# A third decoder layer's attention by four head pairs at a time, and its memory bank scored in turned form

## The chip, the cores and the metric

One core of one Trainium2 chip runs the whole program in one launch. The metric is the device time of a run in microseconds. Times of instructions and stretches come from one profiled execution, whose own time is given below beside the median of the runs.

## What is computed

The program is a decoder of four layers on `x` (16 sequences of 64 tokens, 256 features, so 1024 tokens). Each layer adds a cross attention, an attention of its own kind and a feed-forward part. The change touches two lines of the third layer, here with their functions cut to what matters:

```python
x = x + _L2_xattn_ref(_layernorm(x), ctx_1024, ctx_1024, mask_BxS2_bf0, Wq, bq, Wk, bk, Wv, bv, Wo, bo)
x = x + _L2_attn_ref(_layernorm(x), L2_attn_k, L2_attn_v)

def _L2_xattn_ref(query, key, value, mask, ...):     # 16 heads of 16 features
    q, k, v = heads of query @ Wq.T + bq, key @ Wk.T + bk, value @ Wv.T + bv
    scores = jnp.einsum('bhqd,bhkd->bhqk', q, k) / jnp.sqrt(DK)
    scores = jnp.where(mask[:, None, None, :], -1000000000.0, scores)
    ctx = jnp.einsum('bhqk,bhkd->bhqd', jax.nn.softmax(scores, axis=-1), v)
    return (heads of ctx side by side) @ Wo.T + bo

def _L2_attn_ref(q, k, v):                           # k, v: a bank of 2048 rows of 256
    scores = jnp.einsum('btd,nd->btn', q, k)
    norm = jnp.linalg.norm(scores, axis=-1, keepdims=True)
    gated = jax.nn.gelu(scores / norm * sqrt(2048), approximate=False)
    return jnp.einsum('btn,no->bto', gated, v)
```

Every sequence has a context of 256 rows (`ctx_1024`), the keys and values of the cross attention. All data are 32-bit floats.

## The kernel before

The program is written as blocks; within one, every engine has a function with its instructions in order, and semaphores (`S("...")`) tie the engines together. The third layer's two attentions are one such block: `e2_load` (the DMA queue of SyncE), `e2_pool` (GpSimd), `e2_vector` (VectorE), `e2_scalar` (ScalarE) and `e2_tensor` (TensorE), lines 2230 to 2627. Each engine executes its own list strictly in order; what decides the order of the work is therefore the order of the calls in these functions.

*Cross attention.* The tokens are eight tiles of 128, two sequences each. A unit is one tile and one pair of heads (`PAIRS` is 8, `UNITS_E` 64): its scores are 128 rows (two heads of 64 tokens) by 512 columns (two sequences of 256 keys), one PSUM bank. For a tile, `keys` and `values` on TensorE multiply the context with the two weights, in two halves each; ScalarE keeps the keys (line 2373), VectorE the values with their bias, in columns of 17 of which the last is one (lines 2287 to 2295). GpSimd spreads the queries so that each head has its own 16 rows (line 2270).

Then, per unit: `scores(u)` makes the scores of two units at once, each on 32 of the 128 rows of the array, every second unit (line 2491). `maximum` adds the mask (line 2306), takes the maximum of each row and negates it. `exps` on ScalarE writes the exponentials (line 2386). `turn` transposes them in four pieces (line 2501), ScalarE copies the result (line 2393), and `mix` multiplies it with the values (line 2515): tokens are the rows, 17 columns a head, and the column of ones gives the sum of the exponentials. After eight units VectorE's `divide` divides the tile's mix by these sums, `turn_o` transposes it, ScalarE keeps it, `project` multiplies it with `Wo`, and `add` adds it and the bias to `x` (line 2324). Bank 7 (`SIDE_E`) is shared by everything that is no score, turn or mix: keys, values, the turned output, the projection. Four banks hold scores, two hold turns, one the mix. TensorE's loop has `turn(u)`, `scores(u + 2)` for every second u, `mix(u - 1)`, and for the next tile keys at the units 0 and 1, values at 5 and 7, for the last tile `turn_o` at 2 and `project` at 3.

*The bank.* When all eight tiles are done, `x` is normalised again and turned. For each tile, `bank_scores` makes 4 x 512 scores with tokens as rows; ScalarE squares them with a running sum (the norm), VectorE makes the reciprocal norm by Newton steps (`rstd_of`, line 280), ScalarE applies Gelu with it as the scale, `turn_gated` transposes the 16 pieces (line 2575), ScalarE and VectorE copy them, and `bank_mix` multiplies them with the bank's values in 16 steps of one sum.

`product` (its matmul is line 347 in every trace row) is a sum over so many steps. `Banks` (line 641) remembers for each PSUM bank which semaphore says that its reader is done.

The first layer's cross attention, elsewhere in the program, is written with the forms that the change brings here: a mask and minimum in one instruction (`least`, line 792), exponentials with their sums (line 943), a reciprocal of the sums (line 798), GpSimd multiplying the exponentials with it before they are turned (line 1215), and a mix in turned form (line 1126).

Of the kernel before, what the change touches and what calls it, by code (L numbers as in the profile page):

```python
# [14 lines left out]
P = 128  # L15
# [174 lines left out]
def build(nc, ctx, dram, out):  # L190
# [2043 lines left out]
    CTXT, KT2 = ([work(DC, 512), work(DC, 512)] for _ in range(2))  # L2234
    GATED, GATED_T = (REGION[:, n * 2048:(n + 1) * 2048] for n in range(2))
    VALUES = [work(4, HEADS * DV), work(4, HEADS * DV)]
# [3 lines left out]
    XNE = work(TILES, D)  # L2240
    SM2, PR2, PT2 = ([work(512), work(512)] for _ in range(3))
    OO2, OT2 = ([work(D), work(D)] for _ in range(2))
    MAXES2, RECS_E = [work(2), work(2)], [work(HEADS), work(HEADS)]
    SQUARES, LENGTH = work(4), LANES[0]
    UNITS_E = TILES * PAIRS
    SCORES_E, TURNS_P, MIX_E, SIDE_E = [bank(n) for n in range(4)], [bank(4), bank(5)], bank(6), bank(7)
# [8 lines left out]
    def e2_pool(pool):  # L2255
        for n in range(2):
            nc.gpsimd.memset(VALUES[n], 1.0).then_inc(S("ones"), 1)
        pool.wait_ge(S("mask"), 16)
        for t in range(TILES):
            if t >= 2:  # L2260
                pool.wait_ge(S("l2x masked"), PAIRS * (t - 1))
            nc.gpsimd.tensor_scalar(KEYMASK[t % 2].rearrange("p b k -> p (b k)"), RAW_B[:, t, :], -1e9, None, ALU.mult)\
                .then_inc(S("l2x keymask"), 1)
            for blk in range(DC):
                pool.wait_ge(S("l2x q"), DC * (t // GROUP) + blk + 1)
                if t >= 2:
                    pool.wait_ge(S("l2x scores"), PAIRS * (t - 2) + 4 * (blk + 1))
                for b in range(2):
                    at = 8 * (2 * blk + b)
                    nc.gpsimd.tensor_tensor(  # L2270
                        QUERIES_APART[t % 2][:, at:at + 8, :],
                        QT2[:, blk, t * P + SEQ * b:t * P + SEQ * (b + 1)].unsqueeze(1).broadcast_to([P, 8, SEQ]),
                        K["headmask"].unsqueeze(2).broadcast_to([P, 8, SEQ]), ALU.mult).then_inc(S("l2x queries"), 1)

    def e2_vector(dve):
        c = Chain(dve, S("vector"))
        for t in range(TILES):
            c.go(nc.vector.bn_stats(AllTiles.bn[:, t, :], X[:, t, :]))

        def norm(g, tag):  # L2280
            group_rstd(c, g)
            for t in GROUPS_OF_TILES[g].tiles:
# [3 lines left out]
        def keep_values(t, b):  # L2286
            if b == 0:
                dve.wait_ge(S("ones"), t % 2 + 1)
                if t >= 2:
                    dve.wait_ge(S("l2x mixed"), PAIRS * (t - 1))  # L2290
            dve.wait_ge(S("l2x v"), 2 * t + b + 1)
            for k in range(2):
                nc.vector.tensor_tensor(
                    VALUES[t % 2][:, 2 * b + k, :].rearrange("p (h d) -> p h d", d=DV)[:, :, 0:DH],
                    SIDE_E[:, k * D:(k + 1) * D].rearrange("p (h d) -> p h d", d=DH),
                    E["l2x_bv"].rearrange("p (h d) -> p h d", d=DH), ALU.add).then_inc(S("l2x vs"), 1)

        def maximum(u):
            t = u // PAIRS
            if u % PAIRS == 0:  # L2300
                dve.wait_ge(S("l2x keymask"), t + 1)
            dve.wait_ge(S("l2x scores"), u + 1)
            if u >= 2:
                dve.wait_ge(S("l2x probs"), 2 * (u - 1))
            sm = SM2[u % 2].rearrange("p (b k) -> p b k", k=KEYS)
            nc.vector.tensor_tensor(sm, SCORES_E[u % 4].rearrange("p (b k) -> p b k", k=KEYS), KEYMASK[t % 2], ALU.add)\  # L2306
                .then_inc(S("l2x masked"), 1)
            dve.wait_ge(S("l2x masked"), u + 1)
            c.do(nc.vector.tensor_reduce(MAXES2[u % 2], sm, AX, ALU.max))
            nc.vector.tensor_scalar(MAXES2[u % 2], MAXES2[u % 2], -1.0, None, ALU.mult).then_inc(S("l2x max"), 1)  # L2310

        def divide(t):
            mixes = MIX_E[:, 0:HEADS * DV].rearrange("p (h d) -> p h d", d=DV)
            dve.wait_ge(S("l2x mixed"), PAIRS * (t + 1))
            c.do(nc.vector.reciprocal(RECS_E[t % 2].unsqueeze(2), mixes[:, :, DH:DV]))
            if t >= 2:
                dve.wait_ge(S("l2x o turned"), t - 1)
            nc.vector.tensor_tensor(OO2[t % 2].rearrange("p (h d) -> p h d", d=DH), mixes[:, :, 0:DH],
                                    RECS_E[t % 2].unsqueeze(2).broadcast_to([P, HEADS, DH]), ALU.mult)\
                .then_inc(S("l2x o"), 1)  # L2320
# [868 lines left out]
```

## Time and profile before

| | |
|---|---|
| runs, median of 3 | 1985.7 us (1981.61 to 1986.49) |
| the profiled execution's own time | 1983.16 us |
| its span | 1981.3 us |
| mean granted TensorE clock over the span | 0.853 |
| TensorE matmuls (PE) busy | 1486.6 us, 75% of the span |
| TensorE weight loads (PEld), beside PE | 1057.0 us, 53% |
| VectorE (DVE) busy | 780.6 us, 39% |
| ScalarE (ACT) busy | 570.9 us, 29% |
| GpSimd (POOL) busy | 267.0 us, 13% |

The span is the time from the first to the last instruction in the profile. An engine's busy time is the sum over the whole program, so that the shares are means over stages of different kinds; the third layer's two attentions lie at 905 to 1303 us. A granted clock of 1.00 means the full level of TensorE's clock, 2.4 GHz, and 0.50 the lower one, 1.2 GHz. PE's instructions overlap their weight loads and one another's ends, so the price of one is read from its start to the next one's start.

### The profile page before, as it was taken

To read this page: it belongs to the slowest core of one execution; us is meant where nothing else is said; L and a number is where in the kernel's file an instruction comes from. 1 tells how busy PE (TensorE), PEld (TensorE's weight loads), DVE (VectorE), ACT (ScalarE), POOL (GpSimd) and SP (SyncE) were. 2 spreads that over 40 slices of the span, in tenths; PEclk is the share of its full clock that TensorE was granted. 3 is DMA by queue.
4 is the path that set the end of the run, shared out by engine and by line. 5 is a ranking of instruction groups with operands and counts; after the bars stand their busy time and mean duration, and the time that the engine had idled before them with its cause. 6 is when DMAs were issued, how large, how long until landed. Compare 5 with 4: busy or idle time off the path is not lost. (4 is left out here: it accounts for less than half of the span.)

```text
span 1981.3 us, 23593 instructions
## 1 busy us (share of the span) xinstructions
PE 1486.6 (75%) x8677; PEld 1057.0 (53%) x8678; DVE 780.6 (39%) x2522; ACT 570.9 (29%) x1252; POOL 267.0 (13%) x272
## 2 busy tenths in 40 slices
PE   6999997339991886236999979954999937818993
PEld 3567765227771444122666656644887823416772
DVE  6752456721104547862455542240100035630102
ACT  2224763012110343241444434411222202202120
POOL 0002432030003142002122100002000032030003
PEclk9999999669995898657788869966999968858996
DMA  5120000543332300001000000005555412024342
GB/s 213 43 102 6 17 12 1 227 151 117 117 96 73 75 1 1 0 0 43 11 23 22 1 1 1 1 7 191 170 186 191 153 56 83 1 88 145 114 142 75
DMA packets 59651, 146.52 MB, mean 74 GB/s; under 512 B 16181, under 2 KB 40786, under 8 KB 50834
## 3 DMA queue, kind: packets, MB, share of 16 engines
q1 hardware_dynamic: 54930, 132.43, 19.6%
q0 software_dynamic: 4608, 12.59, 2.0%
q8 instruction: 70, 1.15, 0.2%
q14 instruction: 43, 0.35, 0.1%
HBM read 124.09 MB, written 20.89 MB: 73 GB/s over the span
## 5 line engine op out<-in xcount | busy, mean ns | idle before, releaser
L347 PE MATMUL PS<-work 128*128 128x256 f32 (+4 forms) x2248 | 520.2, 391 | 13.7 <-PEq L272 10.9
L347 PEld LDWEIGHTS PS<-work 128*128 128x128 f32 (+2 forms) x2248 | 407.4, 183 | 115.9 <-issue 27.1
L1553 ACT ACTIVATE work<-PS,work 128x256 f32<-128x256 f32 (+2 forms) x248 | 121.6, 490 | 374.9 <-PE PS L347 374.9
L347 PE MATMUL PS<-params,work 128*128 128x256 f32 (+1 forms) x616 | 152.6, 401 | 21.8 <-DVE X L1808 19.6
L347 PEld LDWEIGHTS PS<-params,work 128*128 128x128 f32 x616 | 116.1, 210 | 44.7 <-issue 24.5
L1571 DVE TENSOR_TENSOR work<-PS,work 128x256 f32<-128x256 f32 (+2 forms) x78 | 33.0, 423 | 255.0 <-PE PS L347 255.0
L1588 POOL DMA_INDIRECT work<-slots_out,work x48 | 45.5, 948 | 611.9 <-SPq L1584 426.5
L347 PE MATMUL PS<-XNT_all,params 128*128 128x512 f32 (+2 forms) x304 | 117.0, 540 | 8.8 <-DVE work L764 2.3
L1561 DVE COPY work<-PS 128x256 f32<-128x256 f32 (+2 forms) x56 | 22.3, 440 | 253.9 <-PE PS L1285 253.9
L1285 PE MATMUL PS<-constants,work 128*128 128x128 f32 x156 | 25.4, 286 | 103.7 <-DMA work<-slots_in 103.6
L1324 POOL DMA_INDIRECT slots_in<-XN_all,work x48 | 50.4, 1049 | 388.6 <-DVE work L1445 374.9
L1215 POOL TENSOR_TENSOR work<-work,recs 128x512 f32<-128x512 f32 x64 | 65.4, 1042 | 260.7 <-DVE recs L798 260.7
L565 PE MATMUL PS<-constants,XN_all 128*128 128x128 f32 x80 | 18.0, 417 | 89.5 <-DVE XN_all L556 89.5
L347 PEld LDWEIGHTS PS<-XNT_all,params 128*128 128x128 f32 (+1 forms) x304 | 46.9, 182 | 62.9 <-issue 48.4
L1285 PEld LDWEIGHTS PS<-constants,work 128*128 128x128 f32 x156 | 17.8, 147 | 117.1 <-DMA work<-slots_in 113.0
L792 DVE CUSTOM_DVE_ANT_0 work<-PS,work 128x256 f32<-128x256 f32 x128 | 46.7, 421 | 71.0 <-PE PS L1098 59.1
L943 ACT ACTIVATE work<-work,least 128x256 f32<-128x256 f32 x128 | 63.5, 498 | 36.1 <-DVE least L792 36.1
L565 PEld LDWEIGHTS PS<-constants,XN_all 128*128 128x128 f32 x80 | 16.0, 221 | 91.7 <-DVE XN_all L556 91.6
L2386 ACT ACTIVATE work<-work 128x256 f32<-128x256 f32 x128 | 58.1, 504 | 18.7 <-DVE work L2310 18.7
L2306 DVE TENSOR_TENSOR work<-PS,work 128x512 f32<-128x512 f32 x64 | 44.0, 688 | 48.1 <-PE PS L2491 48.1
L347 PE MATMUL PS<-params,XNT_all 128*128 128x512 f32 x128 | 59.5, 620 | 0.7 <-ACT XNT_all L2378 0.7
L2501 PE MATMUL PS<-constants,work 128*128 128x128 f32 x256 | 47.7, 318 | 15.8 <-ACT work L2386 15.8
(368 smaller groups left out, 2216.3 us busy)
## 6 DMA issues: line engine op xcount, KB each, us to landing
work<-l2f_experts SPq DMA_DIRECT2D x28, 1024.0 KB, 5.2
work<-l0f_experts SPq DMA_DIRECT2D x14, 1024.0 KB, 5.3
work<-l3f_experts SPq DMA_DIRECT2D x14, 1024.0 KB, 5.2
slots_out<-work SPq DMA_DIRECT2D x68, 128.0 KB
work<-ctxT SPq DMA_DIRECT2D x16, 512.0 KB, 7.9
work<-slots_in SPq DMA_DIRECT2D x62, 128.0 KB, 2.2
params<-params_e SPq DMA_DIRECT2D x1, 4354.0 KB, 31.7
XN_all<-ctx SPq DMA_DIRECT2D x8, 512.0 KB, 3.5
```

Source lines behind the costliest of these rows:

```text
L347: last = nc.tensor.matmul(out_, lhsT(i), rhs(i), start=(first and i == 0), stop=(last_ and i == n - 1))
L565: last = nc.tensor.transpose(PS[:, t % 4 * 512 + q * P:t % 4 * 512 + (q + 1) * P], XN_ALL[:, t, q * P:(q + 1) * P], ident)
L792: nc.vector.tensor_tensor_reduce(SM0[u % 4][:, 2 * r + b, :], bank(r)[:, cut], MASK0[t % 2][:, cut], -1.0, 3e38, ALU.add, ALU.min, LEAST0[ ...
L943: nc.scalar.activation(SM0[u % 4][:, n, :], SM0[u % 4][:, n, :], ACT.Exp, bias=LEAST0[u % 4][:, n:n + 1], scale=-1.0, accum_out=SUMS0[u % ...
L1215: nc.gpsimd.tensor_tensor(part, part, RECS0[u % 4][:, 2 * r:2 * r + 2].unsqueeze(2).broadcast_to([P, 2, KEYS]), ALU.mult).then_inc(S("prob ...
L1285: last = nc.tensor.transpose(TURNED[q][:, at:at + n], rows[0:n, u, q * P:(q + 1) * P], ident[0:n, 0:n])
L1324: nc.gpsimd.indirect_dma_start(slots_in[:, :], bass.IndirectOffsetOnAxis(ap=SLOT_TO[:, n:n + 1], axis=0), XN_ALL[:, n % TILES, :], None).t ...
L1553: nc.scalar.activation(HT[n % 2][:, j, :], PS[:, k % 4 * 512:k % 4 * 512 + size], ACT.Gelu, bias=B1[n % 2][:, j:j + 1]).then_inc(S("gelu"), 1)
L1588: nc.gpsimd.indirect_dma_start(FETCHED[:, n, :], None, slots_out[0:(blocks + 1) * size, :], bass.IndirectOffsetOnAxis(ap=SLOT_FROM[:, n:n ...
L2306: nc.vector.tensor_tensor(sm, SCORES_E[u % 4].rearrange("p (b k) -> p b k", k=KEYS), KEYMASK[t % 2], ALU.add)\
L2386: nc.scalar.activation(PR2[u % 2][:, cut], SM2[u % 2][:, cut], ACT.Exp, bias=MAXES2[u % 2][:, b:b + 1])\
L2501: last = nc.tensor.transpose(TURNS_P[u % 2][:, i * P:(i + 1) * P], PR2[u % 2][:, i * P:(i + 1) * P], ident)
```

## The change

*Cross attention.* The unit stays, but four units (a quad: four pairs of heads of one tile) go together through `scores` (16 matmuls on four groups of 32 rows, the banks 0 to 3) and through `mix`, which now has the values as weights and the probabilities as moving data, so that its result is already turned; four pairs of heads lie in four groups of 32 columns of the array. Since a pair's product also holds each head's features with the other head's probabilities, VectorE's `divide` (which divides nothing any more) picks the right half of each 32 rows by two multiplications with a 0/1 column. `turn_o` falls away. The minimum of the negated, masked scores takes the place of add, maximum and negation; the exponentials come with their sums; VectorE takes the reciprocal two units later; GpSimd multiplies the unit's probabilities with it, before they are turned. Six buffers hold probabilities, eight turned ones. Keys, values and projection of a tile use bank 7 in turn, at the units given by `KEYS_AT`, `VALUES_AT` and `PROJECT_AT`.

*The bank.* The norm of a token's scores is taken from a product: with G the sum of the outer products of the bank's rows (256 x 256, `GRAM`), the squared norm is x G x. G is made at the start of the block: 32 transposes of the bank's keys into `BANK_ROWS`, then two products of 16 steps. The tokens are two halves of four tiles. For each half: normalise, turn, multiply with G (`bank_lengths`), sum the products with x (`squares`), scale x by the reciprocal norm (`scale`), turn again. For the first half this lies in the attention loop, at the units `TURN_AT`, `Z_AT`, `SCALED_AT`; for the second among the first half's bank scores (`..._LATE`). Scores then come turned: for each of 16 cells of 128 bank rows one sum of two steps with 512 tokens, Gelu, and four matmuls that add the cell to four tiles' sums in banks 3 to 6. The 128 transposes, their copies and the squares of the scores fall away.

```diff
+    QUADS, UNITS_E, CELLS = 2 * TILES, 8 * TILES, 16
+    SM2 = [work(512) for _ in range(6)]
+    PT2 = [work(512) for _ in range(8)]
     def e2_pool(pool):
+        for u in range(UNITS_E):
+            t = u // 8 + 1
+            pool.wait_ge(S("l2x recs"), u + 1)
+            nc.gpsimd.tensor_tensor(SM2[u % 6].rearrange("p (b k) -> p b k", k=KEYS), SM2[u % 6].rearrange("p (b k) -> p b k", k=KEYS),
+                                    RECS2E[u % 6].unsqueeze(2).broadcast_to([P, 2, KEYS]), ALU.mult).then_inc(S("l2x probs"), 1)
+            if 2 <= t < TILES:
+                if u % 8 == 1:
+                    queries(t, 0)
+                if u % 8 == 3:
+                    keymask(t)
+                if u % 8 == 5:
+                    queries(t, 1)
+    KEYS_AT, VALUES_AT, PROJECT_AT = {0: 0, 6: 1}, {2: 0, 7: 1}, 3
+    TURN_AT, Z_AT, SCALED_AT = {41: 0, 44: 1}, {49: 0, 52: 1}, {57: 0, 60: 1}
+    TURN_LATE, Z_LATE, SCALED_LATE = {4: 0, 6: 1}, {8: 0, 9: 1}, {11: 0, 13: 1}
     def e2_vector(dve):
-        def maximum(u):
...
+        def least(u):
+            if u % 8 == 0:
+                dve.wait_ge(S("l2x keymask"), u // 8 + 1)
+            dve.wait_ge(S("l2x scores"), u // 4 + 1)
+            if u >= 6:
+                dve.wait_ge(S("l2x probs turned"), u - 5)
+            for b in range(2):
+                cut = slice(b * KEYS, (b + 1) * KEYS)
+                nc.vector.tensor_tensor_reduce(SM2[u % 6][:, cut], bank(u % 4)[:, cut], KEYMASK[u // 8 % 2][:, b, :], -1.0, 3e38,
+                                               ALU.add, ALU.min, LEAST2[u % 6][:, b:b + 1]).then_inc(S("l2x least"), 1)
+        def recs(u):
+            dve.wait_ge(S("l2x exps"), 2 * u + 2)
+            nc.vector.reciprocal(RECS2E[u % 6], SUMS2[u % 6]).then_inc(S("l2x recs"), 1)
...
+        for v in range(UNITS_E + 3):
+            if v < UNITS_E:
+                least(v)
+            if 2 <= v < UNITS_E + 2:
+                recs(v - 2)
+            w = v - 3
+            t, r = w // 8, w % 8
+            if w < 0:
+                continue
+            if w >= 5 and w % 4 == 1:
+                divide((w - 5) // 4)
+            if t + 1 < TILES and r in VALUES_AT:
+                keep_values(t + 1, VALUES_AT[r], bank(7))
+            if t and r == PROJECT_AT:
+                residual(t - 1)
+                if t == 4:
                     norm(0, "l2a")
...
+            if w in Z_AT:
+                squares(0, Z_AT[w], bank(7))
+                if Z_AT[w]:
+                    scale(0)
     def e2_scalar(act):
+        for w in range(UNITS_E):
...
+            if w + 2 < UNITS_E:
+                exps(w + 2)
...
+            keep_turned(w)
+            if t + 1 < TILES and r in KEYS_AT:
+                keep_keys(t + 1, KEYS_AT[r], bank(7))
...
     def e2_tensor(pe):
         def scores(u):
...
+            for b in range(2):
+                for n in range(4):
+                    if b == 0:
+                        banks.wait(n)
+                    at, rows = 8 * (2 * blk + b) + 2 * n, slice(32 * n, 32 * n + 32)
+                    last = nc.tensor.matmul(bank(n)[:, b * KEYS:(b + 1) * KEYS],
+                                            QUERIES_APART[t % 2][rows, at:at + 2, :].rearrange("p h t -> p (h t)"),
+                                            KT2[t % 2][rows, blk, b * KEYS:(b + 1) * KEYS], start=True, stop=True)
+            last.then_inc(S("l2x scores"), 1)
+        def mix(q):
...
+            for b in range(2):
+                for k in range(2):
+                    for n in range(4):
+                        pair = 4 * blk + n
+                        last = nc.tensor.matmul(bank(6)[32 * n:32 * n + 32, P * b:P * (b + 1)],
+                                                VALUES[t % 2][:, 2 * b + k, 32 * pair:32 * pair + 32],
+                                                PT2[(4 * q + n) % 8][:, (2 * b + k) * P:(2 * b + k + 1) * P],
+                                                start=(k == 0), stop=(k == 1))
+            last.then_inc(S("l2x mixed"), 1)
...
+            if g == 0:
+                pe.wait_ge(S("rows kept"), 8)
+                for i in range(DC):
+                    banks.wait(4 + i)
+                    product(bank(4 + i)[:, 0:D], lambda n: BANK_ROWS[:, n, i * P:(i + 1) * P], lambda n: BANK_ROWS[:, n, :],
+                            CELLS).then_inc(S("gram made"), 1)
         scores(0)
+        for w in range(UNITS_E):
+            t, r = w // 8, w % 8
+            turn(w)
+            if w % 4 == 1 and w // 4 + 1 < QUADS:
+                scores(w // 4 + 1)
+            if w >= 5 and w % 4 == 1:
+                mix((w - 5) // 4)
+            if t + 1 < TILES and r in KEYS_AT:
+                keys(t + 1, KEYS_AT[r], 7)
+            if t + 1 < TILES and r in VALUES_AT:
+                values(t + 1, VALUES_AT[r], 7)
+            if t and r == PROJECT_AT:
                 project(t - 1)
...
+        bank_scores(0)
+        bank_scores(1)
+        mix(QUADS - 1)
+        pe.wait_ge(PARAMS_LOADED, 48)
+        for n in range(2 * CELLS):
+            if n == 1:
+                project(TILES - 1)
...
+            if n + 2 < 2 * CELLS:
+                bank_scores(n + 2)
+            bank_mix(n)
```

In `scores`, `turn`, `mix`, `keys`, `values` and `project`, TensorE also waits until the bank that it writes has been read. The context loads of `e2_load` wait for the values of two tiles before, as they did.

## Rows read from the trace of the kernel before

**Rows 1.** Windows of loop, drain and bank: us, PE, PEld, DVE, ACT, POOL, PEclk, DMA, GB/s.

```profile
941.40:1147.00 205.60, 190.89 (x1642) 137.54 (x1644) 116.15 (x249) 97.62 (x206) 32.98 (x30) 0.84 0.04 14
1147.00:1164.80 17.80, 13.92 (x112) 10.19 (x110) 9.72 (x40) 5.52 (x12) 0.00 (x0) 0.50 0.01 2
1164.80:1303.30 138.50, 130.81 (x520) 90.11 (x520) 33.44 (x131) 52.56 (x116) 0.00 (x0) 0.96 0.00 1
```

**Rows 2.** Timeline of one tile: start, us, engine line operation out<-in, count, [idle before <-releaser].

```profile
1004.53 1.98 PE L347 MATMUL PS<-work,params 128*128 128x512 f32 x4
...
1006.55 0.69 ACT L2373 ACTIVATE work<-PS,params 128x512 f32<-128x512 f32 x1 [0.77 <-PE PS L347]
...
1012.83 1.13 PE L347 MATMUL PS<-params,work 128*128 128x256 f32 x4
...
1013.80 0.66 PE L2501 MATMUL PS<-constants,work 128*128 128x128 f32 x4
...
1014.04 0.42 DVE L2324 TENSOR_TENSOR X<-X,PS 128x256 f32<-128x256 f32 x1
...
1014.39 1.13 PE L2491 MATMUL PS<-work 32*128 32x256 f32 x8
...
1015.45 0.65 PE L2515 MATMUL PS<-work 128*64 128x17 f32 x16
1015.57 0.69 DVE L2306 TENSOR_TENSOR work<-PS,work 128x512 f32<-128x512 f32 x1 [0.19 <-PE PS L2491]
...
1017.19 1.99 PE L347 MATMUL PS<-params,work 128*128 128x256 f32 x8
...
1019.32 0.76 DVE L2293 TENSOR_TENSOR work<-PS,params 128x256 f32<-128x256 f32 x2 [2.14 <-PE PS L347]
```

**Rows 3.** Windows around a fall of the clock, the tail, and the first layer's loop.

```profile
1019.40:1022.80 3.40, 2.07 (x29) 1.44 (x27) 3.30 (x7) 1.49 (x3) 2.04 (x2) 1.00 0.00 0
1022.80:1029.60 6.80, 6.80 (x34) 5.24 (x34) 1.74 (x5) 1.82 (x4) 3.46 (x4) 0.50 0.06 9
1135.40:1169.50 34.10, 28.80 (x180) 19.99 (x179) 18.36 (x65) 10.44 (x23) 0.00 (x0) 0.50 0.01 1
179.70:326.50 146.80, 134.50 (x1177) 103.48 (x1175) 79.12 (x366) 93.91 (x299) 61.44 (x61) 1.00 0.04 12
```

**Rows 4.** Timeline, a scores call while the granted clock was 0.50.

```profile
944.92 2.08 PE L2491 MATMUL PS<-work 32*128 32x256 f32 x8
```

**Rows 5.** Timeline of one bank tile on PE, and the last tile's addition on DVE.

```profile
1273.91 3.62 PE L347 MATMUL PS<-params,work 128*128 128x256 f32 x16
...
1277.37 1.95 PE L2575 MATMUL PS<-constants,work 128*128 128x128 f32 x16
...
1279.15 7.03 PE L347 MATMUL PS<-params,XNT_all 128*128 128x512 f32 x16
...
1286.02 3.62 PE L347 MATMUL PS<-XN_all,work 128*128 128x256 f32 x16
...
1302.89 0.42 DVE L2324 TENSOR_TENSOR X<-X,PS 128x256 f32<-128x256 f32 x1 [7.28 <-PE PS L347]
```

**Rows 6.** Timeline, PE's first instructions of the block.

```profile
905.24 3.78 PE L347 MATMUL PS<-work,params 128*128 128x512 f32 x4 [8.39 <-DMA work<-ctxT]
```

**Rows 7.** Timeline of the first layer's attention: least, reciprocal, GpSimd's division, mix, next product.

```profile
231.81 0.42 DVE L792 CUSTOM_DVE_ANT_0 work<-PS,work 128x256 f32<-128x256 f32 x1 [2.77 <-PE PS L1098]
...
232.50 0.42 DVE L792 CUSTOM_DVE_ANT_0 work<-PS,work 128x256 f32<-128x256 f32 x1
...
233.19 0.17 DVE L798 RECIPROCAL recs<-sums 128x4 f32<-128x4 f32 x1
...
233.44 2.04 POOL L1215 TENSOR_TENSOR work<-work,recs 128x512 f32<-128x512 f32 x2 [3.39 <-DVE recs L798]
...
235.71 1.09 PE L1126 MATMUL PS<-work 128*64 128x128 f32 x16
...
236.73 1.13 PE L1138 MATMUL PS<-params,work 128*128 128x256 f32 x4
```

More of the change, by code:

```diff
@@ L2449, in values @@
-        def values(t, b):
-            free.wait(0)
+            banks.until(at, S("l2x ks"), DC * t + i + 1)
+        def values(t, b, to):
+            banks.wait(to)
             for k in range(2):
                 at = (2 * b + k) * P
-                last = product(SIDE_E[:, k * D:(k + 1) * D], lambda i: CTXT[t % 2][:, i, at:at + P],
+                last = product(bank(to)[:, k * D:(k + 1) * D], lambda i: CTXT[t % 2][:, i, at:at + P],
                                lambda i: E["l2x_wv"][:, i, :], DC)
@@ L2472, in queries, with turn_x, bank_lengths @@
-        def queries(g):
+            banks.until(to, S("l2x vs"), 2 * t + b + 1)
+        def turn_x(g, i, at, tag, kept):
+            banks.wait(at)
+            for n, t in enumerate(tiles_of(g)):
+                last = nc.tensor.transpose(bank(at)[:, n * P:(n + 1) * P], XNE[:, t, i * P:(i + 1) * P], ident)
+            last.then_inc(S(tag), 1)
+            banks.until(at, S(kept), DC * g + i + 1)
+        def bank_lengths(g, pair, at):
+            if pair == 0:
+                pe.wait_ge(S("l2a xnT"), DC * (g + 1))
+                pe.wait_ge(S("gram"), DC)
+            banks.wait(at)
+            for n in range(2):
+                t = 4 * g + 2 * pair + n
+                last = product(bank(at)[:, n * D:(n + 1) * D], lambda i: XNT_ALL[:, i, t * P:(t + 1) * P],
+                               lambda i: GRAM[:, i, :], DC)
+            last.then_inc(S("l2a z"), 1)
+            banks.until(at, S("l2a squares"), 4 * g + 2 * pair + 2)
@@ new lines, in project @@
+        def project(t):
+            pe.wait_ge(S("l2x oT"), 2 * t + 2)
+            banks.wait(7)
+            product(bank(7)[:, 0:D], lambda i: OT2[t % 2][:, i, :], lambda i: E["l2x_wo"][:, i, :], DC).then_inc(S("l2x y"), 1)
+            banks.until(7, S("l2x x"), t + 1)
+        for n in range(8):
+            banks.wait(n % 4)
+            for m in range(4):
+                last = nc.tensor.transpose(bank(n % 4)[:, m * P:(m + 1) * P],
+                                           E["l2a_k"][:, m % 2, (2 * n + m // 2) * P:(2 * n + m // 2 + 1) * P], ident)
+            last.then_inc(S("rows turned"), 1)
+            banks.until(n % 4, S("rows kept"), n + 1)
@@ L2473, in queries @@
+        for i in range(DC):
+            keys(0, i, 4 + i)
+        for b in range(2):
+            values(0, b, 6 + b)
+        for g in range(2):
+            pe.wait_ge(S("l2x normed"), 4 * (g + 1))
+            for i in range(DC):
+                turn_x(g, i, i, "l2x x turned", "l2x xnT")
             pe.wait_ge(S("l2x xnT"), DC * (g + 1))
             for i in range(DC):
-                free.wait(0)
-                product(SIDE_E, lambda k: E["l2x_wq"][:, k, i * P:(i + 1) * P],
-                        lambda k: XNT_ALL[:, k, GROUPS_OF_TILES[g].tokens], DC).then_inc(S("l2x q made"), 1)
@@ new lines, in bank_scores, with bank_mix @@
+        def bank_scores(n):
+            g, cell = n // CELLS, n % CELLS
+            pe.wait_ge(S("l2a scaled xnT"), DC * (g + 1))
+            banks.wait(n % 3)
+            product(bank(n % 3), lambda i: E["l2a_k"][:, i, cell * P:(cell + 1) * P], lambda i: XNT_ALL[:, i, HALVES[g].tokens], DC)\
+                .then_inc(S("l2a scores"), 1)
+            banks.until(n % 3, S("l2a gelu"), n + 1)
+        def bank_mix(n):
+            g, cell = n // CELLS, n % CELLS
+            pe.wait_ge(S("l2a gelu"), n + 1)
+            for m in range(4):
+                if cell == 0:
+                    banks.wait(3 + m)
+                last = nc.tensor.matmul(bank(3 + m)[:, 0:D], GATED_T[n % 4][:, m * P:(m + 1) * P],
+                                        BANK_VALUES[cell // 8][:, cell % 8, :], start=(cell == 0), stop=(cell == CELLS - 1))
+                if cell == CELLS - 1:
+                    banks.until(3 + m, S("l2a x"), 4 * g + m + 1)
+            last.then_inc(S("l2a mixed"), 1)
```

441 lines of the change are left out of this document (169 added, 272 removed).

## The prediction

> **What bounds the kernel now.** I cut the span into the stretches of the third layer first, because the change touches nothing else. Its attention loop over eight tiles runs from 941.4 to 1147.0, 205.6 us or 25.7 us a tile, with TensorE (PE) busy 190.89 us of it; a drain of 17.8 us follows, then the memory bank, 138.5 us with PE busy for 130.81 [rows 1]. The other engines are busy for about half of the loop (VectorE, DVE, 116.15 us), so PE sets the pace and 15 us of it are waits. The timeline of one tile prices PE's pieces from start to start: one turn of four transposes 0.59 us (13.80 to 14.39), one scores call 1.06 (14.39 to 15.45), a tile's key half 2.02 until ScalarE (ACT) starts on it, a value half 2.13 until DVE starts (17.19 to 19.32), the projection 0.97 [rows 2].
>
> Then the clock. The loop's mean is 0.84, but it only has two levels: in 3.4 us of which PE was busy 2.07 it was still granted 1.00 (2.4 GHz), and the next 6.8 us ran at 0.50 (1.2 GHz); the tail from 1135.4 stayed at 0.50 for 34.1 us. The first layer, whose attention is already built as this change builds it, held 1.00 for 146.8 us with PE busy 134.50 [rows 3]. At the lower level a scores call shows 2.08 us, against 1.13 at the higher [rows 2, 4].
>
> The bank is different: nothing but PE counts there. In a tile its 16 score passes take 6.87 us (1279.15 to 1286.02, 0.43 for 512 columns), 16 transposes 1.78, half of the mix 3.46 (0.216 for 256 columns), back to back [rows 5].
>
> **The change part by part.** All sums are against the profiled execution's own 1983.2 us (span 1981.3); the median of the runs is 2.5 us above it, which I add at the end.
>
> *Start.* Added: 32 transposes of the bank's rows, eight ACT copies, and the Gram product, 2 x 16 products of two passes, 64 x 0.216 = 13.8 us. The transposes (8 x 0.59, twice that at the lower level) lie in the 8.39 us in which PE waits for the first context [rows 6]. If that cover went, they would cost at most 9.4 us. The Gram product is on the path. Removed from the path: the waits for one shared bank. PE's pieces at the higher level are then keys and values 4 x 1.72 = 6.9, two pairs of turns and queries 2 x (1.2 + 3.4) with two gaps of about 0.8 for ACT's copies (its keys' copy takes 0.69 [rows 2]), and 13.8: 31.5 us after 905.24, plus 1 for some lower clock: first scores at 938, against about 939.5 today (DVE takes the first ones up at 941.4, after two us of a score call at the lower level [rows 4]). Gain 1.5; bounds: 14 lost if nothing else shortens, 5 gained.
>
> *Loop, what it removes.* Per tile: the 17-column mixes (8 x 0.65 [rows 2]), the turn of the output, two of the four score calls, and DVE's separate mask, maximum and negation.
>
> *Loop, what it adds.* GpSimd (POOL) multiplies every unit's probabilities, and PE's row and column groups work four at a time. The first layer shows the same operations. DVE's fused mask-and-minimum runs at 0.345 us each (two in 0.69, 231.81 to 232.50); from the reciprocal to POOL's start is 0.25, and two 128x512 multiplies take 2.04, so 1.02 each; a mix of 16 passes in two column groups takes 1.02 (235.71 to 236.73) [rows 7]. Four groups at a time do not occur in this trace. If four run at once, a quad's 16 score passes take the 1.06 of today's 8 and its 32 mix passes 1.02; if only two do, 1.93 and 1.94. I take the first, nearest to the rows in which two groups cost no more than one; the second stays as a rival. Below four at once there is no gain to bound.
>
> PE's work per tile is then 8 turns of 0.59, 2 x 1.06, 2 x 1.02, four halves of keys and values at 1.72 (four passes of 0.43 or eight of 0.216 [rows 5]) and 0.97, 16.7 us. But I do not think that PE will pace this loop, since every engine executes in order and the waits are now longer. I laid one tile out from the order of the calls, S = 0 at the start of a quad's scores. DVE sees them at 1.18, does the first minimum until 1.87 and only then the reciprocal of a unit two back; POOL and 0.3 of handing over make the turn of that unit start at 3.2, while PE's mix ended at 2.08. In the quad with values and projection: values 3.8 to 5.5; DVE keeps them at 5.9 to 6.6, and the minimum of the next unit stands behind that; so its reciprocal (two units back again) comes at 7.3 and the turn at 8.6; the projection's result is added 7.9 to 9.2, the last minimum ends at 9.9, the turn that precedes the next scores starts at 11.2: period 11.8 us. In the other quad keys, values and keys use one bank in turn: values 6.55 to 8.3, kept at 8.7 to 9.4, keys 9.4 to 11.1, last minimum at 10.1, turn at 11.4: 12.0 us. A tile takes 23.8 us at the higher clock level, 2 less than now, with PE busy 70% of it. ACT, busy 97.62 us of today's loop with the same exponentials and copies [rows 1], hides under it; so does POOL's own 8 x 1.02 with mask and queries, 32.98 us for eight tiles today [rows 1]. If that cover went, each POOL step would stand on the path, as it already does for four units a tile. The context loads wait for the same values two tiles earlier as before, so SP's queue does not move the end.
>
> *Clock in the loop.* Behind the values and the projection PE only has single turns until the next scores. A stretch of that kind, with PE waiting between short pieces, came ahead of today's fall [rows 3]. So I expect one stretch like its 6.8 us per tile, falling on the next quad's scores, mix and keys: 1 us for the scores and 1 to 2 behind them. I take 2.7 (bounds 0 and 6): 26.5 us a tile, 0.8 more than now.
>
> *Loop, the sum.* From first scores to second 8 us; seven tiles of 26.5 less 2.5 for the missing first projection, 183; 12 for the bank's preparation that is moved in, an estimate (two chains in DVE, a norm and a scaling, each of some 20 dependent steps of about 0.2 us, as the reciprocal's 0.17 [rows 7], with four tile operations, 4.5 each, and 3 for turns and the length product); 16 from the last scores to the bank's first. That puts the bank's start at 938 + 8 + 183 + 12 + 16 = 1157 against 1164.8: 8 us gained, because the drain and first norms of today [rows 1] disappear inside, not because the loop is faster.
>
> *Bank.* Per cell 4 score passes of 0.43 and 8 mix passes of 0.216, 3.44 us; 32 of them, 110; turns, lengths and scaled turns of the second half 5.3; last mix and projection 2; 3.5 for a start at the lower level; 2 for four additions at the end, where one of 0.42 stands now [rows 5]. 123 us against 138.5. The 16 transposes a tile are what goes. One Gelu per 3.44 us of PE is covered, as ACT is busy only 52.56 us of today's 138.5 with as many elements [rows 1]; a tight place is the second half's chain (length, norm, scaling, turn), which has about 47 us and needs 46.
>
> **Sum**: 7.8 (the start's 1.5 is in it) + 15.5 = 23.3 us: 1960 for a profiled run, 1962 as a median.
>
> A rule that speaks against moving the division: the Trainium skill, GPSIMD Engine Reference, section 4.1 Engine selection, sends elementwise work on two tensors to VectorE, since GpSimd takes about twice as long. The first layer's rows give 1.02 us against 0.69 for a DVE addition of that shape, 1.5 times [rows 2, 7]. By the page's factor each POOL step would be an estimated 0.36 us longer, four on the path of a tile, and the median 1972.
>
> **Rivals.** (1) PE paces the loop after all, as in the first layer, where scores run three units ahead. For it: six buffers of probabilities; against it: the minimum that stands behind the values. A tile would take 16.7 and three bank waits of 0.6, 18.5 us; 7 x 8 = 56 us more gained, 1906. (2) Slower: the clock stays at the lower level through the loop. In the place described, PE waits longer than now, and the tail shows that PE can stay there for 34 us although busy for 28.80; against it, the first layer's loop never left the higher level [rows 3]. Laid out with doubled PE pieces a tile takes some 36 us. It decides from 29.9 us a tile on, that is when the lower level holds for half of the loop; at two thirds a tile takes 32 and the time is 2000. The Trainium skill's page TensorE: Matmul & The Clock Gate, section HAM oscillation — how this bites in real kernels, tells of a kernel that fell back to the lower clock at every tile since it waited between short bursts; today's loop does so about once a tile [rows 3]. (3) The change doesn't do what it says: four groups run as two pairs. Scores and mixes are then 0.9 us longer each; the mix lies beside DVE's and POOL's chain, so a quad pays 0.9, fourteen of them 12.6: 1974. For it: no row shows four; against it: in the rows with two groups the second came free [rows 2, 7].
>
> **How the numbers follow.** Forecast 0.61, rival 1 0.13, rival 2 0.13, rival 3 0.13. The forecast's own bounds: no clock loss 1943, 6 us a tile 1985. About 0.3%, 6 us, can be told from no change. Faster: nearly all of the forecast (0.57), rival 1, most of rival 3 (0.10): 0.80. Same: 0.08, from the ends of forecast, rival 3 and rival 2. Slower: 0.12, rival 2. The range 1915 to 1985 leaves out the far half of rival 1 and rival 2.
>
> **What would show it.** In the new profile: a tile period of 24 to 28 us with PE idle before turns (released by POOL) and DVE idle before keeping the values; POOL's multiply near 1.02; scores of 16 passes near 1.1 us; granted clock near 0.8; first bank scores near 1157; a bank of 120 to 125 us at 1.00 with no transposes between. The prediction is wrong if PE has no idle before its turns (rival 1), if the clock of the loop is under 0.75 (rival 2), if score starts come in pairs (rival 3), or if the bank waits for the second half's scaling.

## The result: 1940.4 us, nearly twice the forecast gain

The changed kernel takes 1940.36 us (median of four runs, 1938.03 to 1942.34) against 1983.65 for the kernel before; the ratio is 0.978, with a 95% interval of 0.9761 to 0.98. The profiled execution took 1940.53 us with a span of 1938.7. Forecast were 1962 and a range of 1915 to 1985: direction and range held, but the gain of 43.3 us is nearly twice the 23.3 of the forecast's sum (against the median of 1983.65, the forecast of 1962 leaves 21.7).

The windows of the changed kernel (us, PE, PEld, DVE, ACT, POOL, PEclk, DMA, GB/s): from the first scores to the first bank scores, the bank, and two tiles in a row.

```profile
938.97:1144.00 205.03, 149.38 (x1221) 100.83 (x1221) 88.60 (x429) 114.80 (x339) 98.77 (x94) 0.91 0.04 14
1144.00:1264.70 120.70, 117.91 (x454) 78.79 (x452) 13.36 (x57) 23.10 (x38) 0.00 (x0) 1.00 0.00 1
974.51:997.74 23.23, 17.10 (x157) 11.52 (x157) 10.31 (x49) 14.14 (x43) 13.73 (x14) 1.00 0.08 24
997.74:1022.79 25.05, 19.77 (x157) 13.30 (x156) 10.31 (x49) 14.14 (x43) 13.72 (x14) 0.86 0.06 22
```

They answer to [rows 1, 3]. PE's busy time up to the bank has fallen from 204.8 us (190.89 and 13.92) to 149.38, while POOL's has trebled, from 32.98 to 98.77. A tile takes 23.23 us where the clock stays at 1.00 and 25.05 where it falls once; the same instructions stand in both. The bank runs at 1.00 throughout, with PE busy 117.91 of 120.70 us.

The timeline of the changed kernel (start, us, engine line operation):

```profile
898.14 1.05 PE L347 MATMUL PS<-w_ternary,work 128*128 128x256 bf16 x8 [1.10 <-ACT work L2063]
...
919.76 13.98 PE L347 MATMUL PS<-work 128*128 128x256 f32 x64
...
938.97 1.97 PE L2526 MATMUL PS<-work 32*128 32x256 f32 x16
...
986.01 1.15 PE L2526 MATMUL PS<-work 32*128 32x256 f32 x16
...
987.08 1.08 PE L2550 MATMUL PS<-work 128*32 128x128 f32 x32
987.32 0.42 DVE L2327 CUSTOM_DVE_ANT_0 work<-PS,work 128x256 f32<-128x256 f32 x1 [3.07 <-issue]
...
988.01 0.16 DVE L2332 RECIPROCAL work<-work 128x2 f32<-128x2 f32 x1
...
988.25 1.04 POOL L2289 TENSOR_TENSOR work<-work 128x512 f32<-128x512 f32 x1 [0.88 <-DVE work L2332]
...
989.34 0.66 PE L2537 MATMUL PS<-constants,work 128*128 128x128 f32 x4 [1.18 <-POOL work L2289]
...
1046.02 1.15 PE L2526 MATMUL PS<-work 32*128 32x256 f32 x16
...
1061.15 1.12 PE L2537 MATMUL PS<-constants,work 128*128 128x128 f32 x4 [6.18 <-POOL work L2289]
1062.20 2.09 PE L2526 MATMUL PS<-work 32*128 32x256 f32 x16
...
1111.03 1.15 PE L2526 MATMUL PS<-work 32*128 32x256 f32 x16
...
1127.45 2.07 PE L2526 MATMUL PS<-work 32*128 32x256 f32 x16
...
1144.01 3.60 PE L347 MATMUL PS<-XNT_all,params 128*128 128x512 f32 x8
...
1153.37 1.88 PE L347 MATMUL PS<-XNT_all,params 128*128 128x512 f32 x4
1155.09 1.89 PE L2628 MATMUL PS<-XN_all,work 128*128 128x256 f32 x8
1156.81 1.88 PE L347 MATMUL PS<-XNT_all,params 128*128 128x512 f32 x4
...
1265.18 2.71 DVE L1358 BATCH_NORM_STATS2 bn_stats_all<-X 128x6 f32<-128x256 f32 x8 [1.68 <-PEq L272]
```

From 986.01 one reads a quad: scores 1.07 us (to 987.08), DVE's two minima and only then the reciprocal at 988.01, POOL for 1.04, and PE's next turn at 989.34 after 1.18 us of waiting. A bank cell is 3.44 us (1153.37 to 1156.81).

The list of waits from the first scores to the bank says what ends PE's waits for a turn:

```profile
PE PS L2537 <- POOL work L2289: 47.7, 32, 6.2
PE PS L347 <- DVE work L2316: 5.0, 12, 0.4
```

**Where the time went.** The rest of the program varies by some us from run to run. So the stage is measured by itself, from the last product of the stage before (898.14) to the first statistics of the stage behind (1265.18): 367.04 us, against 409.00 in the kernel before (895.80 to 1304.80), of which these are the marks in its timeline:

```profile
895.80 1.05 PE L347 MATMUL PS<-w_ternary,work 128*128 128x256 bf16 x8 [1.10 <-ACT work L2063]
...
939.55 1.75 PE L2491 MATMUL PS<-work 32*128 32x256 f32 x8
...
1164.87 9.44 PE L347 MATMUL PS<-params,XNT_all 128*128 128x512 f32 x16 [0.68 <-ACT XNT_all L2378]
...
1304.80 2.71 DVE L1358 BATCH_NORM_STATS2 bn_stats_all<-X 128x6 f32<-128x256 f32 x8 [1.48 <-PEq L272]
```

The 41.96 us are, by the two timelines: 2.9 up to the first scores (43.75 to 40.83, with 14 us of Gram product in the 40.83), 20.3 between first scores and bank (225.32 to 205.04), 18.8 in the bank (139.93 to 121.17).

### The profile page after: what moved, and what is told of

Its sections match the earlier page's. It is cut to its first block and busy times, and to the rows that moved or that the text cites. A ratio compares the mean times of both kernels' runs of the same rounds, so it can differ in the third digit from the quotient of the medians.

```text
span 1938.7 us, 22688 instructions
## 1 busy us (share of the span) xinstructions
PE 1426.0 (74%) x8165; PEld 1013.5 (52%) x8166; DVE 724.3 (37%) x2590; ACT 556.2 (29%) x1304; POOL 331.0 (17%) x334
## 5 line engine op out<-in xcount | busy, mean ns | idle before, releaser
L347 PE MATMUL PS<-work 128*128 128x256 f32 (+4 forms) x2312 | 534.9, 391 | 13.7 <-PEq L272 10.9
L347 PEld LDWEIGHTS PS<-work 128*128 128x128 f32 (+2 forms) x2312 | 420.0, 184 | 118.2 <-issue 27.9
L347 PE MATMUL PS<-XNT_all,params 128*128 128x512 f32 (+2 forms) x432 | 174.8, 551 | 7.8 <-DVE work L764 2.9
L347 PE MATMUL PS<-params,work 128*128 128x256 f32 (+1 forms) x488 | 107.2, 368 | 24.7 <-DVE X L1808 19.6
L347 PEld LDWEIGHTS PS<-XNT_all,params 128*128 128x128 f32 (+1 forms) x432 | 70.4, 183 | 78.3 <-issue 66.0
L347 PEld LDWEIGHTS PS<-params,work 128*128 128x128 f32 x488 | 82.8, 196 | 41.3 <-issue 28.3
L2289 POOL TENSOR_TENSOR work<-work 128x512 f32<-128x512 f32 x64 | 66.0, 1040 | 116.1 <-DVE work L2332 116.1
L2537 PE MATMUL PS<-constants,work 128*128 128x128 f32 x256 | 44.8, 302 | 47.8 <-POOL work L2289 47.7
L1285 PEld LDWEIGHTS PS<-constants,work 128*128 128x128 f32 x156 | 17.9, 147 | 115.0 <-DMA work<-slots_in 110.9
L792 DVE CUSTOM_DVE_ANT_0 work<-PS,work 128x256 f32<-128x256 f32 x128 | 46.7, 421 | 71.7 <-PE PS L1098 59.8
L2431 ACT ACTIVATE work<-work 128x256 f32<-128x256 f32 x128 | 63.8, 501 | 27.1 <-DVE work L2327 26.6
L2327 DVE CUSTOM_DVE_ANT_0 work<-PS,work 128x256 f32<-128x256 f32 x128 | 48.5, 417 | 58.4 <-PE PS L2526 35.5
L2537 PEld LDWEIGHTS PS<-constants,work 128*128 128x128 f32 x256 | 31.3, 151 | 69.3 <-POOL work L2289 64.3
```

What stands on the lines that cost most here:

```text
L347: last = nc.tensor.matmul(out_, lhsT(i), rhs(i), start=(first and i == 0), stop=(last_ and i == n - 1))
L792: nc.vector.tensor_tensor_reduce(SM0[u % 4][:, 2 * r + b, :], bank(r)[:, cut], MASK0[t % 2][:, cut], -1.0, 3e38, ALU.add, ALU.min, LEAST0[ ...
L1285: last = nc.tensor.transpose(TURNED[q][:, at:at + n], rows[0:n, u, q * P:(q + 1) * P], ident[0:n, 0:n])
L2289: nc.gpsimd.tensor_tensor(SM2[u % 6].rearrange("p (b k) -> p b k", k=KEYS), SM2[u % 6].rearrange("p (b k) -> p b k", k=KEYS), RECS2E[u % 6 ...
L2327: nc.vector.tensor_tensor_reduce(SM2[u % 6][:, cut], bank(u % 4)[:, cut], KEYMASK[u // 8 % 2][:, b, :], -1.0, 3e38, ALU.add, ALU.min, LEAS ...
L2431: nc.scalar.activation(SM2[u % 6][:, cut], SM2[u % 6][:, cut], ACT.Exp, bias=LEAST2[u % 6][:, b:b + 1], scale=-1.0, accum_out=SUMS2[u % 6] ...
```

## The experiments

The stage lengths below are read in the same way. Medians are of four runs each. A ratio is to runs of the kernel before taken beside that kernel (their medians lie between 1980.5 and 1984.5), so ratios and stages can be compared better than medians; where two intervals overlap, the difference between the two kernels rests on the stages of one trace each.

| kernel | median us | ratio to before, interval | stage us |
|---|---|---|---|
| before | 1983.65 | | 409.00 |
| changed | 1940.36 | 0.978, 0.9761 to 0.98 | 367.04 |
| e1_recs_first | 1916.88 | 0.9681, 0.9646 to 0.9716 | 341.35 |
| e2_no_division | 1899.08 | 0.9587, 0.955 to 0.9624 | 322.93 |
| e3_division_on_vector | 1930.81 | 0.9744, 0.9711 to 0.9778 | 358.16 |
| e4_loop_old_bank | 1953.73 | 0.9873, 0.9834 to 0.9911 | 375.47 |
| e5_groups_in_turn | 1952.41 | 0.9841, 0.9811 to 0.9872 | 378.24 |
| e6_filler | 1939.86 | 0.9777, 0.9745 to 0.9809 | 362.82 |
| e7_recs_first_spread | 1908.36 | 0.9619, 0.9587 to 0.9652 | 334.53 |
| e8_spread_division_on_vector | 1908.18 | 0.9649, 0.9619 to 0.9678 | 332.82 |
| e9_spread_recs_ahead | 1907.89 | 0.9646, 0.9616 to 0.9675 | 330.25 |

**The reciprocal ahead of the minimum.** In VectorE's loop:

```diff
-            if v < UNITS_E:
-                least(v)
             if 2 <= v < UNITS_E + 2:
                 recs(v - 2)
+            if v < UNITS_E:
+                least(v)
```

> Only the order of two calls on VectorE changes: the reciprocal of the unit two back stands ahead of the minimum of the new unit, not behind it. Theory (a chain of VectorE and GpSimd paces the loop): the turn behind each mix no longer waits 1.1 to 1.2 us for GpSimd, nor the two turns ahead of the scores for 0.7 and 2.0 us in full; a tile of 23.2 us falls by 2.3 to 4.5 us, seven and a half of them, so 1907 to 1923 us. Rival (bank 7's taking of turns and TensorE's own work pace it): the waits for GpSimd become waits for VectorE and ScalarE on bank 7, the tile stays within 0.7 us, 1935 to 1942 us.

It took 1916.88 us, in the theory's band, and the stage is 25.7 us shorter than the changed kernel's. Of e1, the windows of an undisturbed stretch and of one tile, and PE's first entry in the list of waits from the first scores to the bank (937 to 1117):

```profile
957.00:1038.90 81.90, 65.44 (x584) 44.33 (x576) 43.08 (x208) 54.23 (x163) 50.44 (x48) 1.00 0.09 27
986.03:1006.44 20.41, 16.98 (x157) 11.57 (x156) 10.24 (x49) 14.02 (x43) 13.62 (x14) 1.00 0.08 26
```

```profile
PE PS L2537 <- POOL work L2289: 28.8, 21, 6.0
```

A tile is 20.41 us, 2.8 less, and the waits for POOL fall from 47.7 to 28.8 us; the clock stays at 1.00 for 82 us on end. So the order in DVE's queue sets the pace of the loop, as the hand schedule of the prediction had it.

**No division at all.**

```diff
-            pool.wait_ge(S("l2x recs"), u + 1)
-            nc.gpsimd.tensor_tensor(SM2[u % 6].rearrange("p (b k) -> p b k", k=KEYS), SM2[u % 6].rearrange("p (b k) -> p b k", k=KEYS),
-                                    RECS2E[u % 6].unsqueeze(2).broadcast_to([P, 2, KEYS]), ALU.mult).then_inc(S("l2x probs"), 1)
...
-            pe.wait_ge(S("l2x probs"), u + 1)
+            pe.wait_ge(S("l2x exps"), 2 * u + 2)
```

> GpSimd's multiplication is left out, so the probabilities are not normalised; TensorE's turn waits for the exponentials. Theory: the chain loses GpSimd's step and the reciprocal, a tile comes near TensorE's own work and bank waits, 18.5 to 20 us, so 1906 to 1916 us. Rival (bank 7 and TensorE pace the loop): 1935 to 1942 us.

This kernel leaves the probabilities undivided, so its result is not the program's; it only prices the path. 1899.08 us, below the band of the theory. A tile is 18.96 us, from one odd quad's scores (980.66) to the next (999.62):

```profile
980.66 1.15 PE L2523 MATMUL PS<-work 32*128 32x256 f32 x16
981.73 1.08 PE L2547 MATMUL PS<-work 128*32 128x128 f32 x32
...
989.21 1.13 PE L2523 MATMUL PS<-work 32*128 32x256 f32 x10 [0.60 <-DVE work L2324]
...
999.62 1.15 PE L2523 MATMUL PS<-work 32*128 32x256 f32 x16
```

PE is then the pace, busy for 17.15 us of the tile, with 0.60 us of waiting for DVE in the middle of the even scores. The tile is the theory's; what it had not counted lies outside the tiles: first to second scores 8.42 us (10.85 in the changed kernel), last scores to bank 10.53 (16.56). The stage is 44.1 us shorter than the changed kernel's: that is what waiting for reciprocal and POOL costs there, with what it does to the clock.

**The division on VectorE.** The same multiplication, taken from POOL and issued by DVE behind the reciprocal:

```diff
             nc.vector.reciprocal(RECS2E[u % 6], SUMS2[u % 6]).then_inc(S("l2x recs"), 1)
+            dve.wait_ge(S("l2x recs"), u + 1)
+            nc.vector.tensor_tensor(SM2[u % 6].rearrange("p (b k) -> p b k", k=KEYS), SM2[u % 6].rearrange("p (b k) -> p b k", k=KEYS),
+                                    RECS2E[u % 6].unsqueeze(2).broadcast_to([P, 2, KEYS]), ALU.mult).then_inc(S("l2x probs"), 1)
```

> The multiplication stands on VectorE, right behind the reciprocal. Theory: a step of 1.04 us and 0.25 us of handing over becomes one of about 0.7 us, but the next minimum on VectorE comes 0.7 us later; the two nearly cancel, 1930 to 1948 us. Rival (the price of GpSimd alone counts, as the rule on the choice of the engine has it): 0.5 us less for four steps of each tile, 1922 to 1928 us.

1930.81 us: inside the theory's band, but at its lower end, and the stage is 8.9 us shorter; the interval of its ratio overlaps the changed kernel's. Its timeline shows two durations for the same instruction:

```profile
982.76 1.49 POOL L2267 TENSOR_SCALAR work<-work 128x512 f32<-128x512 uint8 x1 [17.60 <-DVE work L2324]
982.78 1.13 DVE L2331 TENSOR_TENSOR work<-work 128x512 f32<-128x512 f32 x1
...
984.22 4.49 POOL L2276 TENSOR_TENSOR work<-work,constants 128x512 f32<-128x512 f32 x4
...
986.75 1.05 DVE L2331 TENSOR_TENSOR work<-work 128x512 f32<-128x512 f32 x1
...
989.25 0.69 DVE L2331 TENSOR_TENSOR work<-work 128x512 f32<-128x512 f32 x1
```

0.69 us alone, 1.05 and 1.13 beside a POOL instruction. So, alone, the step is 0.35 us shorter than POOL's, and the handing over of 0.24 (988.01 to 988.25) falls away. But a tile at a clock of 1.00 is only 0.3 us shorter, 22.91 (973.29 to 996.20): there the two do nearly cancel. The stage's 8.9 us lie for more than half at the loop's ends: 1.7 between first and second scores (9.20), 3.3 between last scores and bank (13.24); the remaining 3.8 lie between second and last scores.

**The new loop with the old bank.** All of `BANK_ROWS`, `GRAM`, `squares`, `scale` and the turns of x inside the loop are taken out, and the old functions of the bank stand behind the loop, with the norms of both halves:

```diff
-    TURN_AT, Z_AT, SCALED_AT = {41: 0, 44: 1}, {49: 0, 52: 1}, {57: 0, 60: 1}
+    TURN_AT = Z_AT = SCALED_AT = {}
...
+        for t in range(TILES):
+            turn_gated(t)
+            if t + 1 < TILES:
+                bank_scores(t + 1)
+            bank_mix(t)
```

> The new loop with the bank as it was before: no bank rows, no Gram product, no scaling inside the loop, and the old bank stage behind it. Theory (the new bank pays for its shorter stage elsewhere): 14 us of the Gram product and 10 us of preparation in the loop fall away, some 6 us of drain and 19 us of bank come back, so 1935 to 1948 us, no different. Rival (the bank's stage is a gain of its own, as the 16 transposes a tile are): 1955 to 1965 us.

1953.73 us, between the two. The windows of e4, first scores to bank and bank:

```profile
928.67:1135.39 206.72, 149.01 (x1233) 99.84 (x1232) 85.92 (x419) 114.96 (x338) 101.61 (x97) 0.88 0.04 14
1135.39:1274.00 138.61, 129.50 (x520) 89.64 (x520) 33.41 (x132) 52.55 (x115) 0.00 (x0) 0.96 0.00 1
```

By the stage it is 8.4 us longer than the changed kernel: first scores 10.7 us earlier (30.15 after the last product, against 40.83), loop 9.9 earlier, but 11.6 more from the last scores to the bank and 17.4 more in the bank. So of the stage's 42 us, 33.5 come from loop and start, and the new bank gives 8.4 net, less than half of what its own stage shows. The theory's "no different" fell: it had the drain that comes back at 6 us, and it is 11.6; it had 14 us for the Gram product, and the first scores come only 10.7 us earlier.

**The groups one after the other.** In `scores` and `mix` the loop over the group goes outside:

```diff
-            for b in range(2):
-                for n in range(4):
+            for n in range(4):
+                for b in range(2):
```

> The same matmuls of scores and mix in another order: the two (eight) of one group of rows or columns follow each other, where the changed kernel goes round the four groups. Theory (four groups run at once only because neighbours in the order belong to different groups): a quad's scores go from 1.07 us to about 2.2, its mix from 1.01 to about 2.8, and the scores' part is on the path: 2 to 6 us a tile more, 1955 to 1985 us, most of what the change has won. Rival (the array would overlap them in any order, or the mix and scores are hidden): 1936 to 1945 us.

1952.41 us, again between the two. The timeline of e5:

```profile
997.29 1.17 PE L2526 MATMUL PS<-work 32*128 32x256 f32 x16
998.39 2.46 PE L2550 MATMUL PS<-work 128*32 128x128 f32 x32
1000.78 0.66 PE L2537 MATMUL PS<-constants,work 128*128 128x128 f32 x4
```

Scores still take 1.10 us, so for the row groups the order hardly matters; the mix takes 2.39 us for 1.01. The two of a row group and the four of a column group behave apart, which neither theory had.

**Fillers.** In `turn`, ahead of the wait for the probabilities:

```diff
+            banks.wait(4 + u % 2)
+            for _ in range({2: 6, 6: 6, 4: 4, 5: 12}.get(u % 8, 0)):
+                nc.tensor.transpose(bank(4 + u % 2)[:, 0:P], ident, ident)
             pe.wait_ge(S("l2x probs"), u + 1)
-            banks.wait(4 + u % 2)
```

> Unused transposes (26 a tile of about 0.15 us) are put where TensorE waits for GpSimd: ahead of the turn behind each mix and of the two turns ahead of the odd scores. Theory (TensorE's waits bring the falls of the clock, and the falls cost some 4 to 5 us of the loop): the granted clock stays at 1.00 but for the two stops for the norm and the scaling, a tile stays at 23.2 us, 1935 to 1939 us. Rival (the falls come from elsewhere, or the fillers stand in the way): falls as before, 1940 to 1948 us.

The windows of e6, up to the norm's stop and one tile:

```profile
948.50:1054.00 105.50, 88.75 (x794) 63.99 (x790) 48.30 (x235) 62.32 (x186) 55.99 (x53) 1.00 0.06 21
993.94:1017.23 23.29, 20.51 (x185) 14.61 (x184) 10.30 (x49) 14.14 (x43) 13.73 (x14) 1.00 0.07 24
```

By the clock the theory holds: 1.00 for 105 us up to the norm's stop, a tile of 23.29 us. The stage is 4.2 us shorter. The median, 1939.86, lies between the two bands and is not told from the changed kernel's. So the falls of the clock in this loop are worth some 4 to 5 us, as the theory had it, not the 19 of the forecast; the sum is below.

**The norm's and the scaling's steps given out.** On top of e1; `norm_steps` and `scale_steps` are the old functions as generators, which stop after each step:

```diff
-                    norm(0, "l2a")
+                    aside = norm_steps(0, "l2a")
...
-                    scale(0)
+                    aside = scale_steps(0)
+            for _ in range(4):
+                next(aside, None)
```

> The order of the first experiment, and the steps of the first half's norm and scaling on VectorE given out four at a time behind each unit. Theory (in the first experiment these two chains hold up the reciprocals, 4 us each in the quads that take 14.3 and 15.2 us): those quads come near 11 to 12 us, 6 us less than the first experiment, 1908 to 1914 us. Rival (what stops there are the waits of the scaling's transposes and products, not VectorE's queue): 1914 to 1919 us.

1908.36 us. By the timeline the quad with the norm goes from 14.33 us in e1 to 10.89, the one with the scaling from 15.19 to 12.25; the stage is 6.8 us shorter. The theory holds.

**Two more from there.** e8 is e7 with the multiplication of e3. e9 is e7 with this, where `recs_up_to` issues the reciprocals up to that unit that are still to come:

```diff
             if t and r == PROJECT_AT:
+                recs_up_to(v - 1)
                 residual(t - 1)
```

> The kernel of the seventh run with the multiplication on VectorE again. Theory (the price of GpSimd counted only because its step stood at the end of a late reciprocal): with the reciprocal ahead of the minimum the step is mostly covered, and VectorE's own 0.7 us a unit takes as much as it gives, within 4 us of the seventh run, 1904 to 1913 us. Rival (VectorE is the better engine for this step wherever the reciprocal stands): the 8 to 10 us of the third run come again, 1897 to 1902 us.

> The kernel of the seventh run, and the next reciprocal too is taken ahead of the addition of a projection, which waits for TensorE. Theory (the last long wait of a tile, 1.7 us of TensorE for GpSimd ahead of the odd scores, is a reciprocal behind that addition): a tile of 20.4 us falls by 1 to 1.7 us, 1896 to 1902 us. Rival (GpSimd's or ScalarE's queue holds that turn): 1906 to 1911 us.

1908.18 and 1907.89 us; their ratios overlap with that of e7. With the reciprocal early, the engine of the division makes no difference that the runs tell, as the theory had it. In e9 a tile fell only by 0.9 us, to 19.50 (1009.67 to 1029.17), and the stage by 4.3; the time was the rival's. The cause was the theory's all the same, as the same turn shows in e7 (at 997.49) and in e9:

```profile
997.49 0.66 PE L2559 MATMUL PS<-constants,work 128*128 128x128 f32 x4 [1.74 <-POOL work L2289]
...
1017.34 0.66 PE L2566 MATMUL PS<-constants,work 128*128 128x128 f32 x4 [0.34 <-POOL work L2289]
...
1017.93 1.96 PE L2555 MATMUL PS<-work 32*128 32x256 f32 x16
```

The wait falls by 1.4 us, but the scores behind it then take 1.96 us in place of 1.15: their last weight loads wait 0.53 us for DVE's minimum (at 1018.76). All of e1, e7, e8 and e9 beat both kernels; among the last three the runs don't choose.

## Why the prediction was right on the pace and wrong on the clock

**The start** held: Gram product 13.98 us (13.8 worked out), first scores at 938.97 (938), transposes in the shadow of the context. That 938 was hit so closely is in part luck, as the stage before ended 2.3 us later in this run: seen from the last product the gain is 2.9 instead of 1.5.

**The prices** held: scores of four groups 1.07 us, mix 1.01, POOL's step 1.04 against 1.06, 1.02 and 1.02 [rows 2, 7]. Rival 3, groups as two pairs, is out.

**The pace** held: the halves of a tile are 11.50 and 11.73 us (974.51 to 986.01 to 997.74) against 11.8 and 12.0, with PE waiting for POOL before turns. Experiments 1 and 2 show the cause: put the reciprocal first and 2.8 us of each tile go; take the path away and PE paces at 18.96 us, near the 18.5 of rival 1. Rival 1 was what the kernel could become, not what it was.

**The clock in the loop failed.** It is the step "one stretch like its 6.8 us per tile", taken at 2.7 us for each of seven tiles, 18.9 us. From second to last scores the profile has 177.63 us, at a mean clock of 0.93:

```profile
949.82:1127.45 177.63, 130.61 (x1077) 88.19 (x1076) 79.52 (x382) 99.97 (x299) 90.58 (x86) 0.93 0.05 16
```

Seven tiles of 23.23 are 162.6; the quads with the norm and with the scaling take 16.18 and 16.42 us in place of 11.5 and 11.7, 9.4 more, and the length products 1.4. That leaves 4.2 us for the clock, net of what the missing first projection saved. In e6, where the clock stayed up, that quad took 10.82 us (948.03 to 958.85) against 11.5, 0.7 less, so the clock cost some 4.9 us: the term was 14.0 us too large. e6 takes 3.1 us less over the same stretch (174.57, 948.03 to 1122.60), and e4, which has neither norm nor scaling in its loop, takes 167.70 (939.52 to 1107.22), 5.1 above seven tiles. A fall costs 1.8 us (25.05 against 23.23) and doesn't come in each tile; from first scores to bank the granted clock was 0.91, where the prediction expected it near 0.8. The preparation, with 10.8 us for the 12 of the forecast, was right; e4's loop, which lacks it, is 9.9 shorter. The mistake was to take one fall a tile of the old loop as a rule of PE's waits, where the same trace held the first layer's loop, with waits and no fall [rows 3]. The Trainium skill's page TensorE: Matmul & The Clock Gate, section HAM oscillation — how this bites in real kernels, was cited for a kernel that fell at every tile; this loop did not. Rival 2 is out.

**Smaller misses.** First to second scores were 10.85 us (8 taken), and the first projection that is missing saved 0.7 (2.5 taken off). The bank took 119.5 us to its last addition (123): cells 3.44 as worked out, but no start at the lower level, 3.5 us; the second half's scaling, which had been called a tight place, kept PE from nothing (117.91 of 120.70 us busy). "Not because the loop is faster" fell with the clock: a tile averages 24.7 us between 949.82 and 1098.10, the norm's stop included, one less than before. What follows the bank was 2.8 us shorter, which is within the spread of all that lies outside the stage over these runs (1568 to 1576 us).

In sum, against the forecast: start 1.0 later, first quad 2.9 longer, loop 17.4 shorter (the clock 14.0, tiles of 23.23 instead of 23.8 us 4.0, the preparation 1.2, less the 1.8 that the missing first projection did not save), last scores to bank 0.6 longer, bank 3.5 shorter, rest 2.8 shorter: 19.2 of the 19.4 us between 1960 and the profiled 1940.5.

**The rule on the engine.** The Trainium skill, GPSIMD Engine Reference, section 4.1 Engine selection, has GpSimd at about twice VectorE's time for two tensors. Here it is 1.04 against 0.69, 1.5 times, the same as between [rows 2] and [rows 7]. In e3, where the step was on the path, its direction agreed, by 8.9 us of the stage and 0.3 of a tile; in e8, where the reciprocal came early, the engine made no difference that the runs tell.

## What to carry to other kernels

When engines execute in order, write down what stands in front of each instruction that another engine waits for: a two-element reciprocal behind a wait cost 2.8 us of each tile here, and swapping two lines gave more than half of what the whole rebuilding had given. Price a clock that falls by its falls per tile at the new pattern and by what one costs, and put a term that comes from one pattern alone into the range, not into the sum. A stage that gets shorter may have sent its work ahead: the new bank gained 18.8 us in its stage and 8.4 in all.

## What the runs showed of the hardware that was not expected

Four row groups overlap (1.10 us for 16 passes, which at the 0.216 us a pass of [rows 5] would take an estimated 3.5 one after the other) even when the two matmuls of each group follow each other; four column groups overlap much less then (2.39 us against 1.01). Why they differ is open.

A VectorE multiplication of two operands in SBUF takes 0.69 us alone and 1.05 to 1.13 beside a GpSimd instruction that started before it, seven of the 64 in e3. Four others, which started just ahead of a GpSimd instruction, took 0.71 to 0.72, and GpSimd's (line 2276) 1.49 in place of 1.04 (at 1011.06 and 1011.19). The Trainium skill's page SBUF — State Buffer, section 🔬 SBUF: two separate sides, has the two engines share one pair of ports, which the instruction that starts first takes for its whole length. The rows agree that the later of the two is held up; that VectorE waits for the whole of GpSimd's instruction they don't show, as the multiplication at 982.78 ends at 983.91 and GpSimd's instruction at 984.25.

Two tiles with the same instructions in the same order differ by a fall of the clock (974.51 and 997.74). What decides it was not settled; with fillers in PE's waits none fell up to the norm.
